# Raw relative scores from two halves of TensorE's rows, with a key tile and a bank each, and query layouts that are contiguous

**Trace summary.** One profiled execution on the slowest core, in us unless ns is written; L12 is line 12 of the kernel. 1 busy time (PEld: TensorE's weight loads), 2 busy tenths in 40 slices (PEclk: granted clock), 3 DMA queues, 4 the chain that ended last, 5 costly groups with the idle time before them and its releaser, 6 DMA issues. The chain is left out here.

```text
span 2195.6 us, 82585 instructions
## 1 busy us (share of the span) xinstructions
PE 1858.6 (85%) x34824; PEld 1526.0 (70%) x34824; DVE 1485.0 (68%) x2883; ACT 1210.3 (55%) x2137; POOL 1151.5 (52%) x1009
## 2 busy tenths in 40 slices
PE   4998759999999999999832686999999617999998
PEld 3555449999999999999732454777778514666665
DVE  5776647777677777776654895989997684444444
ACT  3223317777777777777533666888885441233222
POOL 1222128888778888877600244777773031444443
PEclk8999859999999999999966897999999855999999
DMA  3000382111111111111210142111110220000001
GB/s 111 0 0 1 107 117 53 44 49 49 41 43 46 52 45 48 41 35 34 76 54 12 39 92 83 58 38 57 57 39 1 80 81 1 1 0 0 0 0 39
DMA packets 109518, 94.68 MB, mean 43 GB/s; under 512 B 65048, under 2 KB 85192, under 8 KB 109240
## 3 DMA queue, kind: packets, MB, share of 16 engines
q1 hardware_dynamic: 94372, 61.72, 10.5%
q10 hardware_dynamic: 14868, 28.78, 5.0%
HBM read 47.95 MB, written 14.75 MB: 29 GB/s over the span
## 5 line engine op out<-in xcount | busy, mean ns | idle before, releaser
L1178 POOL TENSOR_TENSOR rel_probs<-rel_prob_full,rel_probs 128x512 f16<-128x512 f32 x512 | 622.5, 1242 | 183.0 <-ACT rel_prob_full L1160 139.8
L1217 DVE TENSOR_TENSOR rel_top<-rel_max_ps,rel_top 128x512 f16<-128x512 f32 x458 | 313.1, 684 | 183.8 <-PE rel_max_ps L1035 183.0
L1157 ACT ACTIVATE rel_probs<-rel_score_ps 128x512 f16<-128x512 f32 x448 | 267.6, 597 | 204.9 <-PE rel_score_ps L1035 183.0
L1035 PE MATMUL rel_score_ps<-rel_step_q_rel,rel_table_windows 97*128 97x32 f16 x8192 | 334.1, 193 | 3.1 <-issue 3.1
L1160 ACT ACTIVATE rel_prob_full<-rel_score_ps 128x512 f32<-128x512 f32 x512 | 303.2, 592 | 7.4 <-PE rel_score_ps L1035 0.7
L1961 POOL TENSOR_TENSOR heads_probs<-heads_prob_full,heads_probs 128x512 f16<-128x512 f32 (+3 forms) x256 | 248.5, 992 | 104.0 <-DVE heads_probs L1994 63.7
L1035 PEld LDWEIGHTS rel_score_ps<-rel_step_q_rel,rel_table_windows 97*128 97x128 f16 x8192 | 285.3, 100 | 3.8 <-issue 3.8
L2297 POOL TENSOR_TENSOR gelu_parts<-gelu_full,gelu_parts 128x512 f16<-128x512 f32 x128 | 148.1, 1157 | 232.7 <-DVE gelu_parts L2313 232.7
L1027 PE MATMUL rel_max_ps<-rel_step_q_key,KT 96*128 96x64 f16 x4192 | 213.3, 194 | 24.3 <-DMA KT<-key_parts 22.2
L1988 DVE TENSOR_TENSOR heads_biased<-heads_ps,heads_toeplitz 128x512 f32<-128x512 f32 (+3 forms) x384 | 197.8, 542 | 42.1 <-PE heads_ps L1880 40.9
L1035 PE MATMUL rel_max_ps<-rel_step_q_rel,rel_table_windows 96*128 96x64 f16 x4192 | 214.0, 194 | 5.5 <-issue 5.5
(11 more groups left out here) (346 smaller groups left out, 3484.0 us busy)
## 6 DMA issues: line engine op xcount, KB each, us to landing
rel_table_windows<-RS ACTq DMA_DIRECT2D x67, 395.2 KB, 3.7
unit_queries<-causal_QT SPq DMA_DIRECT2D x16, 512.0 KB, 4.2
heads_toeplitz<-bias_tables SPq DMA_DIRECT2D x16, 512.0 KB, 4.2
heads_q<-unit_queries SPq DMA_DIRECT2D x32, 256.0 KB, 4.4
Q<-query_parts SPq DMA_DIRECT2D x96, 64.0 KB
ln_out_weight_stage<-in_L_ffn_W SPq DMA_DIRECT2D x4, 1024.0 KB, 11.4
ln_ffn_weight_stage<-in_L_ffn_W SPq DMA_DIRECT2D x4, 1024.0 KB, 11.5
x_rows<-in_x SPq DMA_DIRECT2D x4, 512.0 KB, 5.5
```

Source lines behind the costliest of these rows:

```text
L1035: last = nc.tensor.matmul(cols[:, :, j:j + together], win[0:rows, u, form, x:x + P], moving[0:rows, u, :, j:j + together], start=False, st ...
L1157: nc.scalar.activation(probs[:, HI, rt, :, q * LB:(q + 1) * LB], pz[:, rt % 2, :].rearrange("p (h l) -> p h l", l=LB), ACT.Exp)
L1178: nc.gpsimd.tensor_tensor(probs[:, LO, rt, :, q * LB:(q + 1) * LB], full[:, rt % 4, :].rearrange("p (h l) -> p h l", l=LB), probs[:, HI, r ...
L1217: nc.vector.tensor_tensor(top[:, u % 2, :], pm[:, rt % 2, :], top[:, u % 2, :], ALU.max).then_inc(raw_free, 1)
```

**Timings so far.**

| What | Before |
|---|---|
| Median of 3 runs | 2200.39 us (2199.74 to 2200.52) |
| Profiled execution: time, span | 2197.27 us, 2195.6 us |
| Granted TensorE clock, mean over the span | 0.923 |
| PE busy | 1858.6 us, 85% |
| DVE busy | 1485.0 us, 68% |
| ACT busy | 1210.3 us, 55% |
| POOL busy | 1151.5 us, 52% |
| First and last start of the float32 exponential of the relative attention | 311.4 us, 1083.6 us |
| First raw matmul of the relative attention | 296.7 us |

**Task.**

```python
def _L0_attn_ref(x, Wq, bq, Wk, bk, Wv, bv, Wo, bo, rel_emb):   # B, L = 2, 1024; N_HEADS = HEAD_DIM = 16
    q = split_heads(lin(x, Wq, bq))
    k = split_heads(lin(x, Wk, bk))
    v = split_heads(lin(x, Wv, bv))
    r = jnp.arange(L)
    idx = r[None, :] - r[:, None] + (MAX_LEN - 1)               # MAX_LEN = 512
    rel = rel_emb[idx]
    qk = jnp.einsum('bhld,bhrd->bhlr', q, k) / np.sqrt(HEAD_DIM)
    qk = qk + jnp.einsum('bhld,lrd->bhlr', q, rel)
    att = jax.nn.softmax(qk, axis=-1)
    out = jnp.einsum('bhlr,bhrd->bhld', att, v)
    return lin(out.transpose(0, 2, 1, 3).reshape(B, L, D_MODEL), Wo, bo)
```

**Patch.** Raw scores use high parts only, for keys as for the table, so a head takes 16 rows of TensorE where its key part took 48. Rows 0 to 63 hold four heads (or four shifts of the table) for one key tile, rows 64 to 127 the same for the next key tile, with an output bank of its own. Four raw tiles are made together, and VectorE reduces four banks in one instruction. The turned maximum and the row use banks of the raw scores. Windows of the table are no longer copied: matmuls read `RS` and `RS2` in place. The layouts of the masked queries put the columns of one matmul side by side. There are 8 more query loads for each 128 queries, and 32 more key loads for each half of the batch.

```diff
+                def raw(n, q):
+
+                    u, b = n % 2, n // STEPS
+                    if q == 0:
+                        pe.wait_ge(raw_laid, n + 1)
+                        if n >= 1:
+                            pe.wait_ge(row_ready, n + 1)
+                    pe.wait_ge(raw_free, 2 * n + q)
+                    for c in range(2):
+                        for g in range(NH // 4):
+                            for i in range(2):
+                                rows = slice(64 * i, 64 * i + 64)
+                                nc.tensor.matmul(pm[:, 2 * c + i, 4 * g * LB:4 * (g + 1) * LB], KT2[rows, b, g, 2 * q + c, :],
+                                                 qk4[rows, u, 4 * g:4 * g + 4, :], start=(g == 0), stop=False)
+                        for j in range(0, LB, 4):
+                            x = place(n, 4 * q + 2 * c, j)
+                            for i in range(2):
+                                rows = slice(64 * i, 64 * i + 64)
+                                last = nc.tensor.matmul(pm[:, 2 * c + i, :].rearrange("p (h l) -> p h l", l=LB)[:, :, j:j + 4],
+                                                        RS2[rows, x:x + P], q4[rows, u, j // 4],
+                                                        start=False, stop=(j == LB - 4))
+                    last.then_inc(raw_ready, 1)
...
-                def raw(t, n, u, rt, b):
-                    if rt == 0:
-                        pe.wait_ge(laid, n + 1)
-                        pe.wait_ge(win_loaded[u], 16 * t + 16)
-                    pe.wait_ge(raw_free, RT * n + rt + 1)
-                    keys(pm[:, rt % 2, :], b, u, rt)
-                    table(pm[:, rt % 2, :], u, rt, 1, q4, RK, 4).then_inc(raw_ready, 1)
...
-                def step(t, u, b, b_next):
+                def step(t, u):
                     n = QT * t + u
-                    for i in range(4):
-                        ahead(t, n, u, i, b, b_next)
-                        score(n, u, i, b)
-                    if u < QT - 1:
-                        order = ("a4", "s4", "a5", "s5", "turn", "a6", "s6", "row", "a7", "s7")
-                    else:
-
-                        order = ("p0", "a4", "s4", "p1", "a5", "s5", "turn", "p2", "a6", "s6", "row", "p3", "a7", "s7",
-                                 "p4", "p5", "p6", "p7")
...
+                    out = lambda *tiles: [pv_tile(t, n, rt) for rt in tiles] if u == QT - 1 else None
+                    if n + 1 < N:
+                        raw(n + 1, 1)
+                    score(n, 0)
+                    score(n, 1)
+                    score(n, 2)
+                    if n + 1 < N:
+                        turn(n + 1)
+                    score(n, 3)
+                    out(0)
+                    score(n, 4)
+                    if n + 1 < N:
+                        row(n + 1)
+                    out(1)
+                    score(n, 5)
+                    out(2)
+                    if n + 2 < N:
+                        raw(n + 2, 0)
+                    score(n, 6)
+                    out(3)
+                    score(n, 7)
+                    out(4, 5, 6, 7)
...
-                            if rt == 2:
-                                windows(act, n + AHEAD, (q + AHEAD) % QT)
-                            if rt == 6:
-                                copy_row(n + 1, (q + 1) % QT)
+                            if rt == 4 and n + 1 < N:
+                                copy_row(n + 1)
...
+            def load_keys(engine, b):
+                for i in range(2):
+                    for hh in range(4):
+                        r = 64 * i + D * hh
+                        for g in range(NH // 4):
+                            head = (4 * g + hh) * D
+                            engine.dma_start(KT2[r:r + D, b, g], kd[HI, head:head + D, b * S:(b + 1) * S].rearrange(
+                                "d (c two t) -> two d c t", two=2, t=P)[i]).then_inc(key_loaded[b], 16)
+                for r in range(6):
                     half_of, i = r // 3, r % 3
...
+                    for r in range(8):
+                        sp.dma_start(Q2[r * D:(r + 1) * D, :, at:at + P], of(HI)).then_inc(q_loaded, 16)
                     for r in range(6):
...
+                def take(n, q):
+
+                    dve.wait_ge(raw_ready, 2 * n + q + 1)
+                    nc.vector.tensor_reduce(top[:, n % 2, :] if q == 0 else rest[:], pm[:].rearrange("p a b -> p b a"),
+                                            X, ALU.max).then_inc(raw_free, 1)
+                    if q == 1:
+                        dve.wait_ge(raw_free, 2 * n + 2)
+                        nc.vector.tensor_tensor(top[:, n % 2, :], rest[:], top[:, n % 2, :], ALU.max).then_inc(top_ready, 1)
...
                 def step(t, u, before=None):
 
                     n = QT * t + u
...
+                    if n + 1 < N:
+                        take(n + 1, 1)
+                    if n + 2 < N:
+                        lay_raw(n + 2, False)
+                    if n + 1 < N:
+                        peaks(n + 1)
+                    if n + 2 < N:
+                        lay_raw(n + 2, True)
+                        lay(n + 2, True)
+                    for rt in CAST:
+                        cast(n, u, rt)
+                    if before is not None:
+                        norm(before, 3 * before)
+                    if n + 2 < N:
+                        lay(n + 2, False)
+                        take(n + 2, 0)
```

More of the change, by code:

```diff
@@ L865, with __init__ @@
     WRAP = 512
-    def __init__(self, nc, k, s, rel, RS, half, quarter):
-        self.nc, self.k, self.rel, self.RS, self.half, self.quarter = nc, k, rel, RS, half, quarter
+    def __init__(self, nc, k, s, rel, RS, RS2, half, quarter):
+        self.nc, self.k, self.rel, self.RS, self.RS2, self.half, self.quarter = nc, k, rel, RS, RS2, half, quarter
+        self.groups = s.sb("rel_groups", [P, 8], F32)
         self.ps = s.banks("rel_ps", 2)
@@ L889, in sync @@
                 x = AHEAD * LB + 1 + l
[L890 to L894, removed]
+                sp.dma_start(RS[r:r + D, x:RW], parts[:, hl, 0:2 * S - 1 - l]).then_inc(self.placed, 16)
+        for i in range(2):
+            for l in range(4):
+                r, x = 64 * i + D * l, AHEAD * LB + 4
+                sp.dma_start(self.RS2[r:r + D, x:RW2], parts[:, HI, 3 + i * P - l:RW2 + i * P - AHEAD * LB - 1 - l])\
+                    .then_inc(self.placed, 16)
     def wait_placed(self, sp):
-        sp.wait_ge(self.placed, 10 * 16)
+        sp.wait_ge(self.placed, 14 * 16)
     def gpsimd(self, pool):
-        quarter, half, masks = self.quarter, self.half, self.masks
-        pool.memset(self.RS[:], 0.0).then_inc(self.cleared, 1)
-        pool.memset(quarter[:], 1.0).then_inc(masks, 1)
+        half, masks = self.half, self.masks
+        pool.memset(self.RS[0:RK], 0.0).then_inc(self.cleared, 1)
+        pool.memset(self.RS[RK:RK + 1], 1.0)
+        pool.memset(half[:], 1.0).then_inc(masks, 1)
         pool.wait_ge(masks, 1)
[L904 to L913, removed]
         pool.affine_select(out=half[:, 0:1], in_=half[:, 0:1], compare_op=ALU.is_ge, fill=0.0,
@@ L939, in vector @@
         link(nc.vector.tensor_tensor(parts[:, LO, :], full[:], parts[:, HI, :], ALU.subtract))
+        link(nc.vector.tensor_reduce(self.groups[:], self.k.ident32[:].rearrange("p (g d) -> p g d", d=D), X, ALU.add))
+        link(nc.vector.tensor_tensor(self.quarter[:], self.groups[:, 0:4], self.groups[:, 4:8], ALU.add))
 NB = B * RT
@@ L965, in relative_attention @@
         mid = s.sb("mid", [P, 2, 8, D], F32)
-        win = s.sb("table_windows", [RK + 1, QT, 2, WIN + 2], F16)
-        qr = s.sb("step_q_rel", [RK + 1, QT, NH, LB], F16)
-        q4 = s.sb("step_q_rel4", [RK, QT, NH, LB], F16)
+        qr = s.sb("step_q_rel", [RK + 1, QT, LB // 2, NH, 2], F16)
         qk = s.sb("step_q_key", [RK, QT, NH, LB], F16)
+        q4 = s.sb("raw_q_rel", [P, 2, LB // 4, NH, 4], F16)
+        qk4 = s.sb("raw_q_key", [P, 2, NH, LB], F16)
         laid = s.sem("step_laid")
-        ones_set = s.sem("ones_row_set")
-        win_loaded = [s.sem(f"window_loaded{u}") for u in range(QT)]
+        raw_laid = s.sem("raw_laid")
         raw_ready = s.sem("raw_ready")
         raw_free = s.sem("raw_taken")
+        top_ready = s.sem("top_ready")
         turned = s.sem("top_turned")
@@ L989, in relative_attention @@
         CAST = (3,)
+        LOADS = 16 * 14
+        N = NB * QT
         with nc.Block() as block:
[L992 to L997, removed]
+            def load_keys(engine, b):
[7 more added lines that the diff above has]
+                for r in range(6):
                     half_of, i = r // 3, r % 3
@@ L1019, in _, with place @@
-                for u in range(QT):
-                    sp.wait_ge(win_loaded[u], 16 * (NB + (u < AHEAD)))
+                        load_keys(sp, 1)
+                sp.wait_ge(q_loaded, LOADS * NB)
             @block.tensor
             def _(pe):
```

(95 more changed lines are left out.)

97 lines of the change are left out of this document (42 added, 55 removed).

**Effect.** The edit cost 7.4% of the run time.

The changed kernel took 2363.19 us (2362.68 to 2365.48) against 2200.45 us before: 1.0736 times as long, 95% interval 1.0717 to 1.0755. The predicted gain of 40 us was a loss of 163 us.

What follows compares the result with a forecast made beforehand. TensorE at 41 to 45 us a round, close to GpSimd's 40, was taken as 45: 16 x 3.3 = 53 us saved, less 15 for the start, net 38, so about 2160 us, range 2115 to 2205.

Steps and rivals of the forecast that it cites:

- TensorE's sum taken for its time: Relative stage: TensorE's work falls from 48.3 to 41 to 45 us a round, beside GpSimd's 40; 45 taken.
- The pause behind a burst: Raw tiles in fours: scores pause about 1 us twice a step, once right behind the copied row.
- The halves overlap: Raw matmuls: a key tile falls from 0.46 to about 0.24 us, or 0.35 if only weight loads count.
- Exact tiles: Exact scores on TensorE: left alone by the change, at 0.72 us a key tile.
- VectorE was predicted at 9 of 11 us a step: VectorE: two reductions, about 2.2 us each, plus a small maximum take about as long as its eight merges did.
- The start: Before TensorE's first work: 38 key loads, about 24 us, and 14 query loads; some 15 us more, once.
- The rival in the prediction: Raw tiles: halves run serially, tile stays 0.46 us; bursts, longer loop and start add up; about 2235 us; slower: 0.14.

**Why the prediction was wrong.**

**The main cause.** The change makes raw tiles in bursts of four through one set of four banks, so TensorE, working in order, has to stand until VectorE has reduced them. It was idle for 139 of 916 us in the stage (88 us of that directly for the two reductions), where it had been idle for 13 of 773, and its mean granted clock fell from 0.99 to 0.71. Making the raw tiles in pairs through two alternating pairs of banks, with the row halves and all loads kept, took 2258.0 us instead of 2363.2: 105 of the 163 us lost. That run also moved the turn and the row and merged one bank at a time, and the shares of these are not separated. Filling the gaps of the changed kernel with idle matmuls, with every wait kept, took 2291.1 us: 72 us of the loss go through the clock. A round was then 52.8 us, still 4.5 us longer than before. The two numbers, 105 and 72, overlap and are not to be added.

**The step that failed: TensorE's sum taken for its time.** The prediction summed TensorE's work (41 to 45 us a round of four steps), set GpSimd's 40 us beside it, and allowed 4 us or less for bursts: 45 us. The round took 57.2 us. TensorE's work was not the error. By the trace's durations at full clock the new stream is about 37 us a round (an estimate): 16 pairs at 0.46, 32 exact tiles at 0.65, eight output tiles at 0.83, and about 2.5 us of turns and rows. That is about 595 us for 16 rounds. The other 320 us of the 916 are 139 us of idle time and, by subtraction, about 180 us of the same work at half clock. Before, the clock took almost nothing: it was at 0.99.

**The pause behind a burst was mis-sized.** The prediction said that scores pause for about 1 us twice a step, which is TensorE's own raw burst. What stands behind a burst is its reduction: 2.29 us each, with two exact tiles (1.3 us) to cover the first, and three exact tiles (1.95 us) to cover the second and its maximum (3.3 us). ScalarE has only two banks of scores ahead of it, so it stops too: it waited 321 us for exact scores instead of 183. GpSimd behind it was idle for 371 us ahead of its subtractions instead of 183, of which 72 and 32 us are the wait for the first one.

**The clock was not in the sum at all.** The burst of four raw tiles took 1.02 us at 2.4 GHz and 1.80 us at 1.2 GHz in the same step.

**The halves overlap, as predicted.** A key tile of raw scores was predicted at 0.24 to 0.35 us instead of 0.46. It took 0.23 us at full clock (24 matmuls for two tiles in 0.46 us). The Trainium skill's page "TensorE: Matmul & The Clock Gate" (Part 3: Packing small matmuls) says that matmuls in separate row groups run concurrently; this trace agrees. It needs neighbours in different halves: with pairs, but all of one half ahead of the other, the kernel took 2443.8 us against 2258.0.

**Exact tiles were said to be untouched.** They went from 0.72 to 0.65 us. Layout and source of the table changed together, and no run separates them. This term was in favour, and missed.

**VectorE was predicted at 9 of 11 us a step.** It was busy 660 us of the stage, 10.3 us a step. The reductions took 2.29 us where 2.2 was estimated, but the small maximum took 1.0 us and the layouts up to 1.4. This sum was no cause of the loss: leaving out one layout of 1.38 us a step took 48 us off VectorE's work and gave 2362.8 us, no change.

**The start** was predicted 15 us longer. The first raw matmul came 14.6 us later (311.3 instead of 296.7 us) and the first float32 exponential 19 us later: 38 key loads were issued in 19.5 us, and TensorE waited 36.5 us for keys where it had waited 22.2. That the 15 was met is in part luck: the prediction's own terms, 24 us of issues instead of 3.8, make 20.

**The rival in the prediction** had the loop through reduction, turn, row and copy as what could go wrong, but tied it to halves that do not overlap, and ended at 2235 us. The halves overlapped, and with them the kernel still took 2363.2 us: the loop and the clock it brought were worse than the whole rival.

**What stays open.** With pairs the kernel is still 48 to 58 us behind. The start is 17 us of that. One VectorE layout less brought 14 us, and laying the raw queries and making the row earlier nothing. Idle matmuls on top raised the clock from 0.87 to 0.94 and left the time at 2255.3 us, but they added a wait of 26 us, so the clock's share with pairs is not known. Rounds of 50.8 us against 48.3, with TensorE idle for 101 us, remain, with waits spread over ScalarE and VectorE. What sets the clock is open too. The sum of idle time does not: in the changed kernel with another order of the layouts and the row TensorE was idle for 180 us at a clock of 0.80, and in the changed kernel for 139 us at 0.71, with 2357 and 2363 us. Whether low clock in the changed kernel also comes from the 64-row matmuls beside the gaps was not separated: with the halves one after the other the clock was 0.62 at 96% busy, so some of it may.

**What to carry to other kernels.**

Halving the work of a full engine pays only if the new order leaves it full: before pricing a burst, write down what the in-order engine does while the other engine drains that burst, and how many banks let it go on. Price lost activity twice, as the wait and as matmuls at half clock around it. When banks are scarce, keep the bursts small, even if a larger reduction is cheaper for the engine that drains: here one reduction of four banks took 2.29 us and four merges 2.76, and pairs with merges were still 105 us faster.

**What the runs showed of the hardware.**

- 24 matmuls on 64 rows (8 of 128 columns, 16 of 64) took 0.96 us at 1.2 GHz with the two row halves alternating, and 1.60 us with one half issued ahead of the other.
- With the 64-row matmuls of one half issued ahead of those of the other, the stage had a mean clock of 0.62 with TensorE 96% busy. Alternating halves in the same kernel had 0.88 at 88% busy. A busy TensorE is not in itself a fast one.
- 24 idle matmuls in three steps of four, into unused columns of a bank, made the kernel 72 us faster. In the version with pairs 18 of them raised the clock from 0.87 to 0.94 and changed nothing in the time, with 26 us of waiting for their bank in it.
- VectorE's float16 products of two tensors in SBUF took 0.43 us (128 x 512) at the start of the stage, with GpSimd still, and 1.38 us beside GpSimd's subtractions. The reductions from PSUM took 2.26 to 2.29 us in both cases. The Trainium skill's page "SBUF — State Buffer" (Who interferes with whom) says that a VectorE instruction with two SBUF inputs contends with a GpSimd instruction that reads SBUF and that a reduction never does; the trace agrees. Moving such an instruction changes its price: 0.67 us became 1.58.
